# Value products of two units in a row, and experts' spreads with 128 rows

## The chip, the cores and the metric

One Trainium2 chip, eight cores. Each core has the tokens of one of two batches and returns one quarter of them; all run the same program on their own data. The metric is the device time of the slowest core, in microseconds (us). A core has TensorE (PE in the views, PEld for its weight loads), VectorE (DVE), ScalarE (ACT), GpSimd (POOL) and SyncE (SP, which here issues transfers). Matmuls write to PSUM, the other tiles lie in SBUF.

## The reference

Two layers, each an attention and a feed-forward part with a modulated layer norm in front and a gated sum behind. The change touches the first attention and the experts of the second layer.

```python
# layer 0: decayed attention, 16 heads of 8 channels, 1024 tokens
scores = einsum('bqhd,bkhd->bhqk', q, k) * scale
scores = scores * exp(-alpha * |i - j|)
attn = softmax(scores, axis=-1)
out = einsum('bhqk,bkhd->bqhd', attn, v) @ Wo.T + bo
# layer 1: 8 experts, two per token with weights w, and a shared one
a1 = gelu(einsum('th,efh->etf', x, Wu) + bu)
y = einsum('etf,ehf->eth', a1, Wd) + bd
out = einsum('te,eth->th', w, y) + 0.1 * (gelu(x @ sWu.T + sbu) @ sWd.T + sbd)
```

## The kernel before

The program is written engine by engine: each stage is a block in which every engine has its own list of instructions, in the order written, and semaphores order them against each other. A wait holds up all that stands behind it on that engine.

**Decayed attention** (`decayed_attention`, about 61 to 240 us). The 16 heads are taken in four sets of four, and each set in 32 units: 128 units in all. A group is eight units (one pair of query blocks, `c`); within a group `s` counts from 0 to 7. Per unit `k` TensorE makes plain scores (`scores`, L1019) ahead; VectorE multiplies them by the decay and takes the row maximum (L1161); GpSimd subtracts the maximum (L944). Ten units later (`LAG`), as unit `b`, TensorE puts scores with tokens as rows into PSUM: in the first two units of a group by turning what VectorE made (`turn`, L1032), in the six others by a product of their own (`across`, L1068). ScalarE takes the exponential into SBUF (`exps`, L1180, two per unit, one for each half `e`), and two units later (`BEHIND`) TensorE multiplies by the values (`values`, L1098: four heads side by side, 128 rows x 32 columns each, in two passes, so eight records). `lines` (L951 to L965), `turn_lines` (L1042), `put_lines` (L1121 and L1186) and `spread` (L977) bring the maxima of a group to the products of `across`. At the end of a group ScalarE saves the sums (`save`, L1190).

Two rings hold this together. `tiles` are three halves of PSUM banks for turned scores, and a unit uses two of them (a group's lines use one); `after(pe, z.emptied, tile_of(b, 1) - 2)` in `across` waits until the half three tiles back has been read. `probsT` holds the exponentials of `PROBS` = 3 units; `after(act, z.pv_done, b + 1 - PROBS)` in `exps` waits until the value products of the unit that lies `PROBS` back are done. The order on TensorE is written out at the end of its list: `weights(b)`, `scores(k + 2)`, `rest_of_weights(b)`, `values(b - 2)`.

The shapes of TensorE's array differ: 64 (or 51) rows x 128 columns in L1019 and L1068, 128 x 128 in L1032 and L1042, 128 x 32 in L1098.

**Attention's output** (`attention_output`, 240 to 267 us) turns and projects the sums, adds them to x on VectorE (L1316) and makes two layer norms. GpSimd clears `rwT_full` and `sel_r` (128 rows, fp32r; L1264 and L1265), copies the 24-row `sel_e` into it (L1266) and subtracts three sets of weights from their rounded values (`low_weights`, L1244). `sel_e` was made by GpSimd at the end of attention (`gating_constants`, L619): row a x 8 + e is one in the 128 columns of expert e, for each of three parts a.

**Experts** (`experts`, `expert_sums`, 517 to 564 us). After a layer norm the gating's weights lie as three bf16 parts of eight rows in `rwT` (24 rows; L1415 and L1416 copy them). `spread_own(e)` (L2627) multiplies 24 rows of `sel_e` by them, which puts expert e's weight on all 128 partitions, and VectorE multiplies the gelu outputs by that (L2694). `hidden` (L2615) and `add` (L2622) are the up and down products, `bd` (L2641) the bias product. GpSimd scales the bias (L2679) and the two steps of the shared expert (L2682).

Of the kernel before, what the change touches and what calls it, by code (L numbers as in the profile page):

```python
# [7 lines left out]
F32 = mybir.dt.float32  # L8
BF16 = mybir.dt.bfloat16
F32R = mybir.dt.float32r  # L10
ALU = mybir.AluOpType
# [105 lines left out]
def build(nc, att_in, ffn_in, mix_in, exp_in, row_in, x_in, out):  # L117
# [4 lines left out]
    with ctx:  # L122
# [19 lines left out]
        m.one_at_e = sb("one_at_e", [P, TILE])  # L142
        m.sel_e = sb("sel_e", [NPART * E, E, P], BF16)
        m.mod = sb("mod", [P, 2 * 6 * B])
# [44 lines left out]
        with nc.sbuf_tensor("ffn_tile", [P, FFN_W], F32) as m.ffn, nc.sbuf_tensor("raw", [P, NG * QB, P], F32) as m.raw:  # L189
            with nc.sbuf_tensor("attention_arena", [P, 34976], F32) as m.arena:  # L190
                load_and_constants(m)
                hC = m.arena[:, 0:N]
                modulated(m)
                mod = Modulation(m)
                layer_norm(m, LayerNorm(m, m.xC, hC, m.scale1(0, 1, 0), m.shift(0, 0, 0), tmp=2 * N, mod=mod),
                           meanwhile=lambda pool: attention_constants(m, pool), loaded=m.x_loaded)
                head_projections(m, hC, mod)
                decayed_attention(m, mod)
            feed_forward(m, mod)
# [385 lines left out]

HELD, PROBS = 2 * (HG - 1) * 2 * P + T, 3
AFTER_AT, BEFORE_AT = (0, 3 * 2 * P, 5 * 2 * P), (None, 0, 2 * P, 3 * 2 * P)
# [21 lines left out]
def gating_constants(m, pool):  # L609


    nc, step = m.nc, m.pool.on(pool)
    nc.gpsimd.memset(m.causal[:, :], 0.0)
    nc.gpsimd.memset(m.one_at_e[:, :], 0.0)
    step(nc.gpsimd.memset(m.sel_e[:, :, :], 0.0))
    step(nc.gpsimd.affine_select(out=m.causal[:, :], in_=m.causal[:, :], compare_op=ALU.is_ge, fill=NEG,
                                 base=0, pattern=[[-1, P]], channel_multiplier=1))
    for part in range(NPART):
        step(nc.gpsimd.affine_select(out=m.sel_e[:, :, :], in_=m.sel_e[:, :, :], compare_op=ALU.not_equal,  # L619
                                     fill=1.0, base=-part * E, pattern=[[-1, E], [0, P]],  # L620
                                     channel_multiplier=1))
    nc.gpsimd.iota(m.countdown[:, :], pattern=[[-1, E]], base=E, channel_multiplier=0,
                   allow_small_or_imprecise_dtypes=True)
    nc.gpsimd.memset(m.one_at_e[:, E:E + 1], 1.0)
    step(nc.gpsimd.tensor_copy(m.causal16[:, :], m.causal[:, :]))


# [193 lines left out]
def decayed_attention(m, mod):  # L821
# [51 lines left out]
    with nc.Block() as block:  # L873
# [131 lines left out]
        def _(pe):  # L1005
# [98 lines left out]
            for k in range(UNITS + LAG + BEHIND):  # L1104
# [7 lines left out]
                if 0 <= k - LAG < UNITS:  # L1112
                    rest_of_weights(k - LAG)
                if 0 <= k - LAG - BEHIND:
                    values(k - LAG - BEHIND)

# [130 lines left out]
def attention_output(m, mod, tmp, norms):  # L1247
# [12 lines left out]
    with nc.Block() as block:  # L1260
        @block.gpsimd
        def _(pool):
            step = m.pool.on(pool)
            nc.gpsimd.memset(m.rwT_full.bitcast(F32)[:, :], 0.0)  # L1264
            step(nc.gpsimd.memset(m.sel_r.bitcast(F32)[:, :], 0.0))  # L1265
            nc.gpsimd.tensor_copy(m.sel_r[0:NPART * E, :], m.sel_e.rearrange("p e c -> p (e c)"))  # L1266
            low_weights(m, pool, FIRST_SPLIT, z.w_high)
# [1228 lines left out]
def experts(m):  # L2496


    nc = m.nc
    with ExitStack() as stack:  # L2500
        def tile(name, width, dt=F32):
            return stack.enter_context(nc.sbuf_tensor(name, [P, width], dt))

        m.x_own = m.xC[:, LEAD:N]
        m.hC, m.arena = tile("ex_h", OWN), tile("ex_tmp", 6144)
        m.rwTf, m.rwT = tile("rwTf", OWN)[0:NPART * E, :], tile("rwT16", OWN, BF16)[0:NPART * E, :]
        norm = LayerNorm(m, m.x_own, m.hC, m.scale1(1, 4, 0), m.shift(1, 3, 0), tmp=0, tokens=OWN, arena=tile("ex_norm", 512))
        expert_sums(m, m.arena, norm, TopTwoGating(m, tile("ex_gating", 1024)))
# [62 lines left out]
def expert_sums(m, tmp, norm, gating):  # L2571
# [3 lines left out]
    nc = m.nc  # L2575
    names = ("up", "gelu", "spread", "shared_scaled", "scaled", "used", "biased", "added", "stored", "sbd")
    z = semaphores(m.sem, "ex_", names)
# [31 lines left out]
    with nc.Block() as block:  # L2609
        @block.tensor  # L2610
        def _(pe):
# [14 lines left out]
            def spread_own(e):  # L2626
                nc.tensor.matmul(wB[e % 2], m.sel_e[:, e, :], m.rwT[:, 0:OWN], start=True, stop=True).then_inc(z.spread, 1)  # L2627

# [11 lines left out]
            spread_own(1)  # L2640
            nc.tensor.matmul(acc, m.l("bd")[0:NPART * E, :], m.rwTf[:, :], start=False, stop=False)  # L2641
            for c in range(PER_E, STEPS + LAG):
# [10 lines left out]
        def _(act):  # L2653
# [13 lines left out]
            for c in range(GELUS_FIRST):  # L2667
                activate(c)
            gating.finish_on_scalar(act)
            for c in range(GELUS_FIRST, STEPS):  # L2670
                activate(c)
            act.wait_ge(z.sbd, 1)
            act.wait_ge(z.used, STEPS)
            nc.scalar.activation(yb, acc, ACT.Identity, bias=sbd).then_inc(z.biased, 1)  # L2674

        @block.gpsimd
        def _(pool):
            pool.wait_ge(m.exp_loaded, 16)
            nc.gpsimd.tensor_scalar(sbd, m.l("sbd"), SHARED, None, ALU.mult).then_inc(z.sbd, 1)  # L2679
            for c in range(PER_E):  # L2680
# [78 lines left out]
```

## Time and profile before

| | us |
|---|---|
| median of 3 runs (565.62 to 593.43) | 575.48 |
| the profiled execution | 565.7 |
| its span, slowest core (core 1) | 563.9 |
| decayed attention, core 1, first `across` to last copy | 61 to 240 |
| attention's output | 240 to 267 |
| experts | 518 to 564 |

| engine | busy us | share of the span |
|---|---|---|
| PE | 467.1 | 83% |
| DVE | 418.8 | 74% |
| ACT | 364.3 | 65% |
| POOL | 249.3 | 44% |

A profile is one execution on the chip, recorded on every core; unless a core is named, rows are those of core 1. Times run from the span's start. Ends of matmuls are modelled: a record lasts longer than the time for which it holds the array, so the pace is read from the starts.

### The profile page before, as it was taken

To read this page: it belongs to the slowest core of one execution; us is meant where nothing else is said; L and a number is where in the kernel's file an instruction comes from. 1 tells how busy PE (TensorE), PEld (TensorE's weight loads), DVE (VectorE), ACT (ScalarE), POOL (GpSimd) and SP (SyncE) were. 2 spreads that over 40 slices of the span, in tenths; PEclk is the share of its full clock that TensorE was granted. 3 is DMA by queue.
4 is the path that set the end of the run, shared out by engine and by line. 5 is a ranking of instruction groups with operands and counts; after the bars stand their busy time and mean duration, and the time that the engine had idled before them with its cause. 6 is when DMAs were issued, how large, how long until landed. Compare 5 with 4: busy or idle time off the path is not lost. (4 is left out here: it accounts for less than half of the span.)

```text
span 563.9 us, 10120 instructions; the slowest of 8 cores (558.0 to 563.9 us)
## 1 busy us (share of the span) xinstructions
PE 467.1 (83%) x3452; PEld 287.9 (51%) x3452; DVE 418.8 (74%) x880; ACT 364.3 (65%) x649; POOL 249.3 (44%) x440
## 2 busy tenths in 40 slices
PE   3916998999999999876899899789879856547897
PEld 2601443434433443355688675558665645436675
DVE  4589987998999898267788646647789799994523
ACT  4571787888888888855632460467377499983642
POOL 4257888688678768460000000004203398970200
PEclk9965999999999999999999999989999787997999
DMA  5047834854330000000000000000090000000000
GB/s 146 15 104 202 257 93 116 249 191 134 105 87 1 3 2 2 2 1 1 1 1 0 1 1 2 0 1 0 2 342 1 0 2 0 0 3 0 1 0 10
DMA packets 9444, 29.29 MB, mean 52 GB/s; under 512 B 2480, under 2 KB 3376, under 8 KB 9008
## 3 DMA queue, kind: packets, MB, share of 16 engines
q1 hardware_dynamic: 7804, 26.33, 15.6%
q10 hardware_dynamic: 1204, 1.77, 1.1%
q0 software_dynamic: 384, 0.53, 0.4%
q8 instruction: 28, 0.46, 0.3%
q14 instruction: 24, 0.20, 0.1%
HBM read 23.38 MB, written 5.24 MB: 51 GB/s over the span
## 5 line engine op out<-in xcount | busy, mean ns | idle before, releaser
L1180 ACT ACTIVATE attention_arena<-bank 128x512 f32<-128x512 f32 x256 | 140.7, 596 | 37.5 <-PE bank L1032 29.0
L1161 DVE CUSTOM_DVE_ANT_0 attention_arena<-bank,attention_arena 128x1024 f32<-128x1024 f32 x128 | 149.6, 1221 | 6.4 <-PE bank L1019 5.9
L944 POOL TENSOR_TENSOR attention_arena<-attention_arena 128x256 f32<-128x256 f32 x128 | 76.7, 613 | 24.6 <-DVE attention_arena L1161 23.4
L1098 PE MATMUL bank<-attention_arena 128*32 128x256 f32 x1024 | 81.6, 391 | 0.4 <-ACT attention_arena L1180 0.2
L1976 POOL TENSOR_TENSOR scaled_low<-ffn_tile,scaled_high 128x512 fp32r<-128x512 f32 x8 | 10.4, 1296 | 141.5 <-ACT scaled_high L2038 141.5
L1019 PE MATMUL bank<-attention_arena 64*128 64x512 bf16 x256 | 51.3, 399 | 19.9 <-DMA attention_arena<-k_parts 14.0
L2491 POOL TENSOR_TENSOR mixer_arena<-mixer_arena 128x1536 f32<-128x1536 f32 x15 | 51.5, 3442 | 6.0 <-ACT mixer_arena L2419 6.0
L114 PE MATMUL bank<-ident 128*128 128x128 f32 x340 | 44.9, 284 | 0.1
L114 PEld LDWEIGHTS bank<-ident 128*128 128x128 f32 x340 | 42.9, 200 | 3.4 <-issue 2.4
L1068 PE MATMUL bank<-attention_arena 51*128 51x256 bf16 x384 | 37.7, 274 | 2.8 <-ACT attention_arena L1180 1.3
L1032 PE MATMUL bank<-ident,attention_arena 128*128 128x128 f32 x256 | 38.2, 283 | 0.0
L1098 PEld LDWEIGHTS bank<-attention_arena 128*32 128x32 f32 x1024 | 20.3, 108 | 34.6 <-ACT attention_arena L1180 23.2
L2433 ACT ACTIVATE bank<-mixer_arena 128x1024 f32<-128x1024 f32 x32 | 34.5, 1111 | 4.1 <-DVE mixer_arena L2473 4.1
L1032 PEld LDWEIGHTS bank<-ident,attention_arena 128*128 128x128 f32 x256 | 27.2, 141 | 15.8 <-ACT attention_arena L1180 12.4
L1068 PEld LDWEIGHTS bank<-attention_arena 51*128 51x128 bf16 x384 | 11.0, 94 | 44.1 <-ACT attention_arena L1180 32.5
L2375 PE MATMUL bank<-ident,mixer_arena 128*128 128x128 f32 x64 | 11.6, 310 | 25.7 <-DVE mixer_arena L2473 25.7
L2465 DVE CUSTOM_DVE_ANT_0 mixer_arena<-bank,mixer_arena 128x768 f32<-128x768 f32 x32 | 30.6, 958 | 2.3 <-ACT bank L2433 0.9
L1019 PEld LDWEIGHTS bank<-attention_arena 64*128 64x128 bf16 x256 | 12.5, 94 | 32.5 <-DMA attention_arena<-q_parts 12.4
L1603 PE MATMUL bank<-rounded_rwT,rounded_sel_e 128*128 128x512 f32 x48 | 23.7, 514 | 2.2 <-ACT rounded_rwT L1416 0.9
L2694 DVE TENSOR_TENSOR ex_tmp<-ex_tmp,bank 128x512 f32<-128x512 f32 x16 | 10.3, 684 | 18.2 <-PE bank L2627 17.7
L1121 DVE CAST attention_arena<-bank 3x512 bf16<-3x512 f32 x16 | 11.0, 689 | 17.0 <-PE bank L1042 17.0
L2659 ACT ACTIVATE ex_tmp<-bank,late 128x256 f32<-128x256 f32 x36 | 14.7, 474 | 13.4 <-PE bank L2615 13.3
(388 smaller groups left out, 1007.4 us busy)
## 6 DMA issues: line engine op xcount, KB each, us to landing
late<-exp_w SPq DMA_DIRECT2D x1, 4694.5 KB, 17.4
attention_arena<-q_parts SPq DMA_DIRECT2D x32, 96.0 KB
ffn_tile<-ffn_w SPq DMA_DIRECT2D x1, 3072.0 KB, 14.5
attention_arena<-before_folded SPq DMA_DIRECT2D x8, 144.0 KB
attention_arena<-k_parts SPq DMA_DIRECT2D x24, 48.0 KB
att_tile<-att_w SPq DMA_DIRECT2D x1, 1037.0 KB, 8.0
attention_arena<-q_parts SPq DMA_DIRECT2D x16, 64.0 KB
attention_arena<-q_folded SPq DMA_DIRECT2D x7, 144.0 KB
```

The costliest lines, as they stand in the source:

```text
L114: m.nc.tensor.matmul(out[:, 0:P], m.ident[:, :], m.ident[:, :], start=True, stop=True)
L944: nc.gpsimd.tensor_tensor(own(k), own(k), t.rowmax[:, k % 32:k % 32 + 1].broadcast_to([P, 2 * P]), ALU.subtract).then_inc(z.lowered, 1)
L1019: mm = nc.tensor.matmul(score[k % 2][:, h * SUP:(h + 1) * SUP], t.q[g % 2][rows, e, u % 2, i * P:(i + 1) * P], t.k[g % 2][rows, e, u % 2, ...
L1032: mm = nc.tensor.transpose(tile[:, (2 * q + i) * P:(2 * q + i + 1) * P], own(k)[:, s * P:(s + 1) * P], m.ident[:, :])
L1068: mm = nc.tensor.matmul(tiles[tile_of(b, e) % 3][:, q * 2 * P:(q + 1) * 2 * P], t.kf[g % 2][rows, q, keys:keys + P], t.qf[rows, g % 2, q, ...
L1098: mm = nc.tensor.matmul(pv[32 * h:32 * (h + 1), :], t.vstat[g % 2][:, j, h, :], t.probsT[:, b % PROBS, h // 2, h % 2, :], start=(s == 0), ...
L1161: nc.vector.tensor_tensor_reduce(weighted(k), score[k % 2][:, :], t.decay[:, start:start + T], 1.0, NEG, ALU.mult, ALU.max, t.rowmax[:, k ...
L1180: nc.scalar.activation(t.probsT[:, b % PROBS, e].rearrange("p q t -> p (q t)"), tiles[tile_of(b, e) % 3], ACT.Exp).then_inc(z.emptied, 1)
L1603: return m.nc.tensor.matmul(out, m.sel_r[:, e * P:(e + 1) * P], m.rwT_full[:, s * SUP:(s + 1) * SUP], start=True, stop=True)
L2433: nc.scalar.activation(dA[h][:, :], t.span[:, h, :], ACT.Exp, scale=t.A[:, h * DS + n:h * DS + n + 1]).then_inc(z.decayed, 1)
L2465: nc.vector.tensor_tensor_reduce(g, dA[h][:, 0:LEAD], g, 1.0, 0.0, ALU.mult, ALU.add, t.carry[:, at:at + 1]).then_inc(z.folded, 1)
L2491: ins = nc.gpsimd.tensor_tensor(t.g[:, n % GB, :, FEW:T], over_halves(t.Bs[:, n % BB, FEW:T]), t.u[:, :, FEW:T], ALU.mult)
```

## The change

Three things change. `values` are issued for two units behind each other, in every odd unit, and `PROBS` becomes 4 (the arena grows by the fourth buffer). `sel_e` is gone: `sel_r`, with 128 rows, is made directly by a function `expert_rows`, in `attention_output` and again at the start of the experts' block. The experts' spreads and the bias product use all 128 rows, in fp32r and fp32, with the rows beyond 24 cleared; ScalarE waits for the first scaling of the shared expert (which GpSimd does behind the clearing) before it copies the gating's weights.

```diff
-HELD, PROBS = 2 * (HG - 1) * 2 * P + T, 3
+HELD, PROBS = 2 * (HG - 1) * 2 * P + T, 4
...
 def gating_constants(m, pool):
...
-    step(nc.gpsimd.memset(m.sel_e[:, :, :], 0.0))
...
-    for part in range(NPART):
-        step(nc.gpsimd.affine_select(out=m.sel_e[:, :, :], in_=m.sel_e[:, :, :], compare_op=ALU.not_equal,
-                                     fill=1.0, base=-part * E, pattern=[[-1, E], [0, P]],
-                                     channel_multiplier=1))
...
+def expert_rows(m, pool):
+    nc, step = m.nc, m.pool.on(pool)
+    rows = m.sel_r[:, :].rearrange("p (e c) -> p e c", e=E)
+    step(nc.gpsimd.memset(m.sel_r.bitcast(F32)[:, :], 0.0))
+    for part in range(NPART):
+        step(nc.gpsimd.affine_select(out=rows, in_=rows, compare_op=ALU.not_equal, fill=1.0, base=-part * E,
+                                     pattern=[[-1, E], [0, P]], channel_multiplier=1))
...
-                if 0 <= k - LAG - BEHIND:
-                    values(k - LAG - BEHIND)
+                last = k - LAG - BEHIND
+                if last > 0 and last % 2:
+                    values(last - 1)
+                    values(last)
...
 def attention_output(m, mod, tmp, norms):
...
-            step(nc.gpsimd.memset(m.sel_r.bitcast(F32)[:, :], 0.0))
-            nc.gpsimd.tensor_copy(m.sel_r[0:NPART * E, :], m.sel_e.rearrange("p e c -> p (e c)"))
+            expert_rows(m, pool)
             low_weights(m, pool, FIRST_SPLIT, z.w_high)
...
 def experts(m):
...
-        m.rwTf, m.rwT = tile("rwTf", OWN)[0:NPART * E, :], tile("rwT16", OWN, BF16)[0:NPART * E, :]
+        m.rwTf_full, m.rwT_full, m.sel_r = tile("rwTf", OWN), tile("rwTr", OWN, F32R), tile("ex_sel", E * P, F32R)
+        m.rwTf, m.rwT = m.rwTf_full[0:NPART * E, :], m.rwT_full[0:NPART * E, :]
...
-                nc.tensor.matmul(wB[e % 2], m.sel_e[:, e, :], m.rwT[:, 0:OWN], start=True, stop=True).then_inc(z.spread, 1)
+                nc.tensor.matmul(wB[e % 2], m.sel_r[:, e * P:(e + 1) * P], m.rwT_full[:, :], start=True,
+                                 stop=True).then_inc(z.spread, 1)
...
-            nc.tensor.matmul(acc, m.l("bd")[0:NPART * E, :], m.rwTf[:, :], start=False, stop=False)
+            nc.tensor.matmul(acc, m.l("bd"), m.rwTf_full[:, :], start=False, stop=False)
...
             for c in range(GELUS_FIRST):
                 activate(c)
+            act.wait_ge(z.shared_scaled, 1)
             gating.finish_on_scalar(act)
...
         def _(pool):
+            nc.gpsimd.memset(m.rwT_full.bitcast(F32)[:, :], 0.0)
+            nc.gpsimd.memset(m.rwTf_full[:, :], 0.0)
+            expert_rows(m, pool)
             pool.wait_ge(m.exp_loaded, 16)
-            nc.gpsimd.tensor_scalar(sbd, m.l("sbd"), SHARED, None, ALU.mult).then_inc(z.sbd, 1)
+            nc.gpsimd.tensor_scalar(sbd, m.l("sbd"), SHARED, None, ALU.mult)
```

## Rows read from the trace of the kernel before

**Rows 1.** The spans of the cores: us from first to last instruction, TensorE's granted clock.

```profile
core 0: 560.1 us, clock 0.959
core 1: 563.9 us, clock 0.952
```

**Rows 2.** Waits, 100 to 220 us: engine, tile, line, awaited work: us, times, longest.

```profile
PEld bank L1068 <- ACT attention_arena L1180: 20.8, 48, 0.4
...
PEld bank L1068 <- POOL attention_arena L977: 2.4, 3, 0.8
```

**Rows 3.** Timeline of PE, 144.7 to 146.3: start, length, engine, line, tiles, count, idle.

```profile
144.48 0.40 PE L1098 MATMUL bank<-attention_arena 128*32 128x256 f32 x4
144.84 0.39 PE L1068 MATMUL bank<-attention_arena 51*128 51x256 bf16 x4
145.07 0.38 PE L1019 MATMUL bank<-attention_arena 64*128 64x512 bf16 x2
145.38 0.64 PE L1098 MATMUL bank<-attention_arena 128*32 128x256 f32 x8
145.98 0.39 PE L1068 MATMUL bank<-attention_arena 51*128 51x256 bf16 x4
```

**Rows 4.** Timeline of ACT around the same unit.

```profile
144.19 0.60 ACT L1180 ACTIVATE attention_arena<-bank 128x512 f32<-128x512 f32 x1
...
145.33 0.60 ACT L1180 ACTIVATE attention_arena<-bank 128x512 f32<-128x512 f32 x1
```

**Rows 5.** Timeline of PE, 148.5 to 153.9: the two turned units of a group.

```profile
149.37 1.10 PE L1032 MATMUL bank<-ident,attention_arena 128*128 128x128 f32 x8
...
150.72 0.40 PE L1042 MATMUL bank<-ident,attention_arena 128*128 128x128 bf16 x4
151.05 0.64 PE L1098 MATMUL bank<-attention_arena 128*32 128x256 f32 x8
151.62 0.66 PE L1032 MATMUL bank<-ident,attention_arena 128*128 128x128 f32 x4
...
153.69 0.39 PE L1068 MATMUL bank<-attention_arena 51*128 51x256 bf16 x4
```

**Rows 6.** Timeline of PE in the experts, 537 to 540: a spread between other products.

```profile
537.30 1.03 PE L2622 MATMUL bank<-ex_tmp,late 128*128 128x256 f32 x4
538.26 0.28 PE L2627 MATMUL bank<-rwT,sel_e 24*128 24x256 bf16 x1
538.47 1.13 PE L2615 MATMUL bank<-ex_h,late 128*128 128x256 f32 x4
```

**Rows 7.** Timeline of PE, 272 to 275: products of 512 fp32r columns in a row.

```profile
272.24 0.39 PE L105 MATMUL bank<-scaled_n_low,kp_high 128*128 128x512 f32 x1
272.47 0.39 PE L106 MATMUL bank<-scaled_n_high,kp_high 128*128 128x512 f32 x1
```

**Rows 8.** Timeline of PE, 88 to 92: scores that wait for keys.

```profile
91.31 0.39 PE L1019 MATMUL bank<-attention_arena 64*128 64x512 bf16 x2 [1.80 <-DMA attention_arena<-k_parts]
```

**Rows 9.** Line 619: ns min/median/max, first and last start in us, shapes.

```profile
L619 POOL TENSOR_SCALAR_AFFINE_SELECT sel_e<-sel_e x3: 1081/1081/1082, 228.6 to 231.1; 24x1024 bf16<-24x1024 bf16 x3
```

**Rows 10.** Groups by line: busy us, mean ns, idle before, who ended it.

```profile
L635 POOL TENSOR_SCALAR_AFFINE_SELECT sel_n<-sel_n 96x256 bf16<-96x256 bf16 x48 | 19.3, 403 | 7.4 <-POOL sel_n L633 0.6 <-POOL sel_n L635 0.5
```

**Rows 11.** Timeline of POOL, 239.5 to 254: the start of attention's output.

```profile
241.91 1.03 POOL L1266 CAST rounded_sel_e<-sel_e 24x1024 fp32r<-24x1024 bf16 x1
...
247.53 2.33 POOL L1244 TENSOR_TENSOR vp_low<-ffn_tile,vp_high 128x1024 fp32r<-128x1024 f32 x1
```

**Rows 12.** Timeline of DVE, 239.5 to 254: the two additions to x.

```profile
247.98 2.43 DVE L1316 SCALAR_TENSOR_TENSOR xC<-ffn_qkv,gate,xC 128x512 f32<-128x512 f32 x1
251.11 0.75 DVE L1316 SCALAR_TENSOR_TENSOR xC<-ffn_qkv,gate,xC 128x512 f32<-128x512 f32 x1 [0.70 <-ACT ffn_qkv L1334]
```

**Rows 13.** Timeline of POOL, 516 to 531: the start of the experts.

```profile
517.99 0.23 POOL L2679 TENSOR_SCALAR small<-late 128x1 f32<-128x1 f32 x1 [12.79 <-POOLq L2359]
526.60 3.10 POOL L2682 TENSOR_SCALAR ex_tmp<-ex_tmp 128x512 f32<-128x512 f32 x2 [8.38 <-ACT ex_tmp L2659]
```

More of the change, by code:

```diff
@@ L142, in build @@
         m.one_at_e = sb("one_at_e", [P, TILE])
-        m.sel_e = sb("sel_e", [NPART * E, E, P], BF16)
         m.mod = sb("mod", [P, 2 * 6 * B])
@@ L189, in build @@
         with nc.sbuf_tensor("ffn_tile", [P, FFN_W], F32) as m.ffn, nc.sbuf_tensor("raw", [P, NG * QB, P], F32) as m.raw:
-            with nc.sbuf_tensor("attention_arena", [P, 34976], F32) as m.arena:
+            with nc.sbuf_tensor("attention_arena", [P, 36000], F32) as m.arena:
                 load_and_constants(m)
@@ L612, in gating_constants @@
     nc, step = m.nc, m.pool.on(pool)
-    nc.gpsimd.memset(m.causal[:, :], 0.0)
     nc.gpsimd.memset(m.one_at_e[:, :], 0.0)
-    step(nc.gpsimd.memset(m.sel_e[:, :, :], 0.0))
+    step(nc.gpsimd.memset(m.causal[:, :], 0.0))
     step(nc.gpsimd.affine_select(out=m.causal[:, :], in_=m.causal[:, :], compare_op=ALU.is_ge, fill=NEG,
                                  base=0, pattern=[[-1, P]], channel_multiplier=1))
-    for part in range(NPART):
-        step(nc.gpsimd.affine_select(out=m.sel_e[:, :, :], in_=m.sel_e[:, :, :], compare_op=ALU.not_equal,
-                                     fill=1.0, base=-part * E, pattern=[[-1, E], [0, P]],
-                                     channel_multiplier=1))
     nc.gpsimd.iota(m.countdown[:, :], pattern=[[-1, E]], base=E, channel_multiplier=0,
@@ L1262, in _ @@
         def _(pool):
-            step = m.pool.on(pool)
             nc.gpsimd.memset(m.rwT_full.bitcast(F32)[:, :], 0.0)
-            step(nc.gpsimd.memset(m.sel_r.bitcast(F32)[:, :], 0.0))
-            nc.gpsimd.tensor_copy(m.sel_r[0:NPART * E, :], m.sel_e.rearrange("p e c -> p (e c)"))
+            expert_rows(m, pool)
             low_weights(m, pool, FIRST_SPLIT, z.w_high)
@@ L2575, in expert_sums @@
     nc = m.nc
-    names = ("up", "gelu", "spread", "shared_scaled", "scaled", "used", "biased", "added", "stored", "sbd")
+    names = ("up", "gelu", "spread", "shared_scaled", "scaled", "used", "biased", "added", "stored")
     z = semaphores(m.sem, "ex_", names)
@@ L2671, in _ @@
                 activate(c)
-            act.wait_ge(z.sbd, 1)
+            act.wait_ge(z.shared_scaled, 1)
             act.wait_ge(z.used, STEPS)
```

## The prediction

> **What bounds the kernel now.** I read the spans of the cores first. The profiled execution took 565.7 us; its slowest core, core 1, spans 563.9 and core 0 560.1 [rows 1], so 1.8 us lie around the span. Then I looked for the stage that the first half of the change touches, decayed attention (about 61 to 240 us), and asked in the view of waits and in the timeline what sets its pace, because the share of busy time does not tell: TensorE (PE), VectorE (DVE) and ScalarE (ACT) are all busy for most of it.
>
> In the waits from 100 to 220 us the largest one of TensorE is that of the score products of other tokens (L1068) for the exponentials (L1180): 48 times, 0.4 us at a time [rows 2]. The timeline shows the loop behind it. In a plain unit TensorE runs L1068 at 144.84, the plain scores (L1019) at 145.07, the value products (L1098) at 145.38, and the next L1068 at 145.98 [rows 3]: 0.23 + 0.31 + 0.60 = 1.14 us. On ScalarE the exponential of the unit before starts at 144.19 and takes 0.60, so it ends at 144.79; L1068 starts 0.05 later, at 144.84, and the first exponential of its own unit at 145.33 [rows 4]. That is 0.65 + 0.49 = 1.14 us, a closed ring. It exists because three halves of PSUM hold turned scores (`tiles`) and a unit fills two of them: `across(b)` must wait for the first exponential of unit b - 1, and nobody can run further ahead. The reader is to see that both times agree: TensorE's own work in such a unit is only 0.03 us shorter than the ring. The value products alone hold TensorE 0.57 us (151.05 to 151.62, where the next product waits for nobody) [rows 5], so its work is 0.23 + 0.31 + 0.57 = 1.11 us.
>
> The ring governs six units of each group of eight. In the two others (`turn`, L1032) TensorE is the limit: 149.37 to 153.69, 4.32 us for two units [rows 5]. A group takes 4.32 + 6 x 1.14, less 0.03 at its end, 11.13 us.
>
> **Value products in pairs.** Nothing is removed: the same matmuls run, but the even unit (0, 2, ... of a group) has none and the odd one has those of units b - 3 and b - 2. Behind them on TensorE's queue stands `across(b + 1)`, and behind that the exponentials of unit b + 1.
>
> A pair's length is not in the trace. One unit's products are two passes, the second 0.24 us behind the first (144.48, where the first half started at 145.38 - 1.14 = 144.24) [rows 3]. A second unit adds two passes of 0.22 (four equal passes of 256 columns take 1.03 in the experts, (1.03 - 0.38) / 3) [rows 6] to 0.24: 0.43 to 0.48, and I take 0.45, as the weights of the second are loaded ahead. So a pair holds TensorE 0.57 + 0.45 = 1.02 us.
>
> Odd unit: 0.23 + 0.31 + 1.02 = 1.56 us from `across` to `across`; the ring (1.14) has long closed, so TensorE is late by 0.42 and ScalarE idles. Even unit: TensorE is done after 0.45 us (the next product has the scores' shape, see below), but its next `across` needs this unit's own first exponential, so the ring again takes 1.14. Two plain units take 2.70 in place of 2.28: +0.42. The pair just ahead of the turned units takes 2.70 in place of 1.14 + 1.11: +0.45. The time won in the even unit cannot be used, as there is no fourth half of PSUM; the fourth buffer that is added lies behind the exponentials, in `probsT`, and only keeps them from waiting for the later value products.
>
> Turned units: the first loses its 0.57 us of value products, and the lines product (L1042) runs into the next turn without a change of the array's shape. Such a change costs about 0.09: scores of 512 columns are followed by value products after 0.31 [rows 3], but equal products of 512 columns follow each other after 0.23 [rows 7]. So 0.33 (150.72 to 151.05) becomes 0.24; the second unit gets the pair, +0.45. Sum: -0.57 - 0.09 + 0.45 = -0.21.
>
> The Trainium skill (TensorEngine Tiling (Array Packing), Key Properties) says that a change of the tiling mode drains TensorE. The trace agrees, with 0.31 against 0.23, and by this rule alone pairs should win: that is the first rival, with its 551 us, against 579.9 by the ring.
>
> A group: 0.42 + 0.42 + 0.45 - 0.21 = +1.08 us. Fifteen groups give 16.2. The last one has no scores left, its odd units are shorter by 0.31, and counts 0.5. In four of the groups TensorE waits for the copied lines (L977; three such waits, 2.4 us, from 100 to 220) [rows 2]; the later TensorE hides some 0.25 of each, -1.0. Together +15.7 us; with passes at the bounds and the turned units 0.1 either way, 14.0 to 16.8. Core 1 also waits 1.80 us for the second group of keys, at 91.31 in the third group [rows 8]. By then TensorE would be about 3 us later, so this wait vanishes on that core (0 to -1.8): -1.8.
>
> **The constants of the experts.** At the end of attention GpSimd (POOL) loses a memset and three selects of 1.08 us [rows 9]: nothing, as nobody in that stage waits for them. In `attention_output` the copy of 1.03 us at 241.91 [rows 11] gives way to three selects on 128 rows. Nearest rows: 1.08 us for 24 x 1024 [rows 9], and 0.403 for 96 x 256, which is 1.61 for 1024 columns [rows 10]. I take 1.08, the nearer in columns, with 0.14 between two ((231.1 - 228.6) / 2 - 1.08): 3.7 in place of 1.0, 2.7 us later (to 4.1). Queued behind are the three subtractions of `low_weights`; the last would run from 250.2 to 252.5 in place of 247.53 to 249.86 [rows 11]. Its readers are the products of the next stage, behind two layer norms, so for them it is covered. But VectorE is not: the addition to x at L1316 took 2.43 us when it met that subtraction at 247.98, and 0.75 at 251.11, when GpSimd was done [rows 12]. Now the second one at 251.11 meets it, waits until 252.5 or, if the first addition pushes GpSimd back, 253.2, and ends 1.2 to 2.0 us later. The layer norm's statistics stand behind it on VectorE. I take +1.6; bounds 0 and 2.5.
>
> The Trainium skill (GPSIMD Engine Reference, Key points) says that GpSimd shares its SBUF interfaces with VectorE and that instructions with two SBUF inputs contend; the trace agrees, 2.43 against 0.75; without it the sum would lose the 1.6 and read 578.3.
>
> **Experts.** GpSimd now has three memsets and three selects at the stage's start, at most six times 1.22, 7.3 us; the first scaling of the shared expert starts at 526.60, 8.6 us after GpSimd's first work at 517.99 [rows 13], which covers them; what sticks out would delay the first down products by as much. ScalarE's new wait is for that scaling, done at 526.60 + 3.10 / 2 = 528.15; the copies behind it come after the turned parts of the gating, which VectorE delivers later still. The bias product has more rows and the same columns: nothing. The norm's VectorE work of one column could meet a select (at most 1.1 us): +0.5, 0 to 1.5.
>
> The spreads get 128 rows in fp32r. Now a spread starts 0.31 behind the last product (537.30 + 1.03 - 0.38 = 537.95 to 538.26), and 0.21 later the next follows, whose second pass starts at 538.79 (three passes of 0.22 before its end less 0.38) [rows 6]: 0.84 us. With one shape: 0.22, then 0.19 (between 0.23 / 2, if 256 columns cost half of 512 [rows 7], and 0.22, the pace of the products around it), then 0.22: 0.63. So -0.21 for seven spreads and -0.3 for the first two with the bias product, -1.8 us; TensorE has no idle time there, so it counts in full. Bounds -2.4 (0.11 in place of 0.19) and 0.
>
> **Sum.** 15.7 - 1.8 + 1.6 + 0.5 - 1.8 = +14.2. Core 1 stays the slowest at 578.1 (core 0: 560.1 + 16.0 = 576.1), and 579.9 us with what lies around the span. Against 565.7 that is +2.5%. The profiled run is at the low end of the three (565.62, 575.48, 593.43), 9.8 below their median; a median that lies as far above 579.9 would read 589.7.
>
> **Rivals.** *Faster: TensorE alone sets the pace.* If the waits of rows 2 are only TensorE's order seen from outside, two plain units come to 0.45 + 1.56 = 2.01 us, a group to 4.11 + 3 x 2.01 = 10.14 in place of 11.13, and with the +0.3 of the other terms the time is 565.7 - 15 + 0.3 = 551. For it: TensorE is never idle by more than 0.03 in a plain unit. Against it: L1068 follows the exponential by the same 0.05 in every plain unit. It decides whether an even unit takes less than 1.14. Chance 0.08.
>
> *No change: the odd unit's delay is taken back.* If two units together still take 2.28, as TensorE needs only 2.01, what is left is the turned units, 16 x -0.21, and +0.3: 562.6. It needs a free half of PSUM, which the code does not show. A weaker form, half the delay taken back, gives about 572. Together 0.25.
>
> *Slower as summed*, 575.5 to 586.5: 0.65; slower still (a pair with full drains inside, or the median above): 0.02.
>
> The likeliest case's own range is 575.5 (565.7 + 14.0 - 1.8 - 2.4) to 586.5 (565.7 + 16.8 + 2.5 + 1.5). For 8 in 10 it is widened to the half-absorbed case and to the raised median: 569 to 590. About 2% is what a measurement of this kernel can tell from no change; 577.0 is that border, and a fifth of the likeliest case lies under it. So slower 0.8 x 0.65 + 0.02 = 0.54, within 2% 0.25 + 0.13 = 0.38, faster 0.08.
>
> **What would show it.** Groups of eight at 12.2 us between two copies at L1190 (now 11.13); `across` to `across` alternating 1.56 and 1.14; more idle time of ScalarE ahead of L1180; the second L1316 at about 2 us; spreads 0.2 behind the product in front of them. An even unit shorter than 1.14, or a pair shorter than 0.95, would prove the sum wrong.

## The result, and the profile after

The changed kernel is slower: the ratio of its time to that of before is 1.0248, with a 95% interval of 1.0181 to 1.0316. It is clear of no change; whether the loss is above or below 2% is not settled. The medians of all four runs of each are 586.1 and 572.8 us. Ratios here and below leave out the runs in which a whole die was slow, but some that are left have two cores at a lower clock in the experts (on cores 4 and 5 of the profiled execution these take 44.1 us, from the first shared product to the end, in place of 38.0). That execution took 581.9 us, 580.0 of them on core 2, the slowest; rows of the changed kernel are those of core 2 unless a core is named.

The spans of the cores, which answer to [rows 1]:

```profile
core 0: 573.3 us, clock 0.958
core 1: 575.8 us, clock 0.946
core 2: 580.0 us, clock 0.944
```

The page's groups of the attention, before (L1180, L1098) and after (its lines stand five to seven further down: L1103 was L1098, L1187 was L1180, L1073 was L1068), then the waits from 100 to 230 us, which answer to [rows 2]:

```profile
L1180 ACT ACTIVATE attention_arena<-bank 128x512 f32<-128x512 f32 x256 | 140.7, 596 | 37.5 <-PE bank L1032 29.0
L1098 PE MATMUL bank<-attention_arena 128*32 128x256 f32 x1024 | 81.6, 391 | 0.4 <-ACT attention_arena L1180 0.2
```

```profile
L1187 ACT ACTIVATE attention_arena<-bank 128x512 f32<-128x512 f32 x256 | 140.8, 596 | 46.7 <-PE bank L1037 27.2
L1103 PE MATMUL bank<-attention_arena 128*32 128x256 f32 x1024 | 70.5, 394 | 0.0
```

```profile
PEld bank L1073 <- ACT attention_arena L1187: 41.3, 60, 0.9
```

The value products took less of TensorE: 70.5 us busy, where the page of before had 81.6. What the pairs save is real. But the wait of the products of other tokens for the exponential has grown from 20.8 us in 48 waits [rows 2] to 41.3 in 60, over a window 10 us longer, and ScalarE's idle time ahead of its exponentials from 37.5 to 46.7 us. TensorE is busy for a shorter time and waits for longer.

The plain units, in the timeline of PE (start, length, line, tiles, count, idle time in front and its releaser), to set beside [rows 3]; the view ends at 152.3 and counts only two of the four records of its last line:

```profile
149.52 0.39 PE L1073 MATMUL bank<-attention_arena 51*128 51x256 bf16 x4 [0.53 <-ACT attention_arena L1187]
149.75 0.38 PE L1024 MATMUL bank<-attention_arena 64*128 64x512 bf16 x2
150.06 1.07 PE L1103 MATMUL bank<-attention_arena 128*32 128x256 f32 x16
151.06 0.39 PE L1073 MATMUL bank<-attention_arena 51*128 51x256 bf16 x4
151.30 0.38 PE L1024 MATMUL bank<-attention_arena 64*128 64x512 bf16 x2
152.21 0.28 PE L1073 MATMUL bank<-attention_arena 51*128 51x256 bf16 x2 [0.53 <-ACT attention_arena L1187]
```

The odd unit, with the pair, runs from 149.52 to 151.06: 1.54 us. The even unit has nothing to do after the scores of 151.30 and still ends at 152.21, because its next product waits for its own first exponential: 1.15, the 1.14 of the ring with rounding. Two units take 2.69 in place of 2.28.

The turned units, which answer to [rows 5]:

```profile
156.43 1.09 PE L1037 MATMUL bank<-ident,attention_arena 128*128 128x128 f32 x8
...
157.78 0.40 PE L1047 MATMUL bank<-ident,attention_arena 128*128 128x128 bf16 x4
158.01 0.61 PE L1037 MATMUL bank<-ident,attention_arena 128*128 128x128 f32 x4
...
159.46 1.07 PE L1103 MATMUL bank<-attention_arena 128*32 128x256 f32 x16
160.47 0.39 PE L1073 MATMUL bank<-attention_arena 51*128 51x256 bf16 x4
```

They take 4.04 us (156.43 to 160.47) in place of 4.32. Here TensorE sets the pace, and the pair gains 0.28. A group shows in ScalarE's timeline, from one save (L1197) to the next:

```profile
148.52 0.39 ACT L1197 ACTIVATE raw<-bank 128x256 f32<-128x256 f32 x1 [0.37 <-PE bank L1103]
...
160.60 0.38 ACT L1197 ACTIVATE raw<-bank 128x256 f32<-128x256 f32 x1 [0.37 <-PE bank L1103]
```

It is 12.08 us against 11.12, on all eight cores; the four groups that wait for copied lines take 12.33 against 11.49, and the last interval 8.27 against 7.90 (11.02 on core 2, see the last section). Core 0 takes 177.4 us from the first save to the last, against 164.3 before.

VectorE and GpSimd in `attention_output` (L1316 is now L1321, L1244 now L1251), which answer to [rows 11, 12]:

```profile
264.35 2.87 DVE L1321 SCALAR_TENSOR_TENSOR xC<-ffn_qkv,gate,xC 128x512 f32<-128x512 f32 x1
267.48 2.50 DVE L1321 SCALAR_TENSOR_TENSOR xC<-ffn_qkv,gate,xC 128x512 f32<-128x512 f32 x1 [0.26 <-ACT ffn_qkv L1339]
```

```profile
258.36 3.57 POOL L629 TENSOR_SCALAR_AFFINE_SELECT rounded_sel_e<-rounded_sel_e 128x1024 fp32r<-128x1024 f32 x3 [0.15 <-POOL rounded_sel_e L627]
...
264.32 2.35 POOL L1251 TENSOR_TENSOR kp_low<-ffn_tile,kp_high 128x1024 fp32r<-128x1024 f32 x1
266.62 2.80 POOL L1251 TENSOR_TENSOR vp_low<-ffn_tile,vp_high 128x1024 fp32r<-128x1024 f32 x1
```

Both additions now meet a subtraction: 2.87 and 2.50 in place of 2.43 and 0.75. Measured from the last save, the second ends after 14.26 us (11.76 + 2.50), where it ended after 12.51 (11.76 + 0.75): 1.75 later.

The experts' spreads, which answer to [rows 6]:

```profile
562.30 1.03 PE L2628 MATMUL bank<-ex_tmp,late 128*128 128x256 f32 x4
562.98 0.47 PE L2633 MATMUL bank<-rwTr,ex_sel 128*128 128x256 f32 x1
563.28 1.02 PE L2621 MATMUL bank<-ex_h,late 128*128 128x256 f32 x4
```

The record of the spread starts 0.03 behind the last pass of the product in front of it. That pass starts at 562.95 and the second pass of the product behind at 563.50: 0.55 us in place of 0.84. TensorE has no gap left there.

VectorE and GpSimd in the layer norm at the experts' start, before on core 1, then after (L429 was L430):

```profile
519.95 0.16 DVE L430 SCALAR_TENSOR_TENSOR small<-ex_norm,small 128x1 f32<-128x1 f32 x1
```

```profile
537.54 0.70 DVE L429 SCALAR_TENSOR_TENSOR small<-ex_norm,small 128x1 f32<-128x1 f32 x1
```

```profile
537.14 3.57 POOL L629 TENSOR_SCALAR_AFFINE_SELECT ex_sel<-ex_sel 128x1024 fp32r<-128x1024 f32 x3
```

The instruction of one column starts beside the first select and takes 0.70 us in place of 0.16; it ends 0.01 behind that select, on all eight cores. From the turned products in front of this norm (L388, before L389) to the first shared product it takes 6.4 us in place of 5.85, again on all eight.

**The difference between the two profiled executions** comes to 16.1 us, 563.9 on core 1 against 580.0 on core 2. Up to the first save it is +2.4 (73.1 and 75.5 us; the eight cores scatter over 71.3 to 74.5 before and 72.2 to 76.0 after). From first to last save it is +13.9 (166.3 and 180.2): 13.1 for the pairs by core 0, -1.9 for core 1's wait for keys [rows 8], which no core shows after, and +2.8 because core 2's last group ran at half of TensorE's clock (last section). The rest, from the last save, is -0.3. It hides stretches of lower clock: core 1 of before had lost 3.3 us there against its core 0 (324.5 and 321.2), with a granted clock of 0.50 from 375 to 377 and from 443 to 447 us, and core 2 of after 1.0 against its core 0 (324.3 and 323.3). On core 0 alone the change costs 13.3 us: -1.9 up to the first save, +13.1 to the last, +2.1 behind it.

### The profile page after: what moved, and what is told of

It is laid out like the page before. It is cut to its first block and busy times, and to the rows that moved or that the text cites. A ratio compares the mean times of both kernels' runs of the same rounds, so it can differ in the third digit from the quotient of the medians.

```text
span 580.0 us, 10128 instructions; the slowest of 8 cores (572.3 to 580.0 us)
## 1 busy us (share of the span) xinstructions
PE 458.2 (79%) x3452; PEld 293.8 (51%) x3452; DVE 420.5 (72%) x880; ACT 364.3 (63%) x649; POOL 253.8 (44%) x444
## 5 line engine op out<-in xcount | busy, mean ns | idle before, releaser
L1187 ACT ACTIVATE attention_arena<-bank 128x512 f32<-128x512 f32 x256 | 140.8, 596 | 46.7 <-PE bank L1037 27.2
L1981 POOL TENSOR_TENSOR scaled_low<-ffn_tile,scaled_high 128x512 fp32r<-128x512 f32 x8 | 10.4, 1295 | 142.3 <-ACT scaled_high L2043 142.3
L1103 PE MATMUL bank<-attention_arena 128*32 128x256 f32 x1024 | 70.5, 394 | 0.0
L1024 PE MATMUL bank<-attention_arena 64*128 64x512 bf16 x256 | 51.5, 400 | 18.2 <-DMA attention_arena<-k_parts 11.8
L1073 PE MATMUL bank<-attention_arena 51*128 51x256 bf16 x384 | 38.3, 278 | 26.8 <-ACT attention_arena L1187 25.9
L1073 PEld LDWEIGHTS bank<-attention_arena 51*128 51x128 bf16 x384 | 11.0, 94 | 65.1 <-ACT attention_arena L1187 60.8
L114 PEld LDWEIGHTS bank<-ident 128*128 128x128 f32 x340 | 41.2, 194 | 4.5 <-issue 3.5
L114 PE MATMUL bank<-ident 128*128 128x128 f32 x340 | 43.4, 278 | 0.0
L1103 PEld LDWEIGHTS bank<-attention_arena 128*32 128x32 f32 x1024 | 27.3, 111 | 30.1 <-ACT attention_arena L1187 12.3
L640 POOL TENSOR_SCALAR_AFFINE_SELECT sel_n<-sel_n 96x256 bf16<-96x256 bf16 x48 | 19.5, 406 | 7.4 <-POOL sel_n L638 0.6
L2478 DVE TENSOR_TENSOR_SCAN mixer_arena<-bank,mixer_arena 128x256 f32<-128x256 f32 x32 | 22.2, 735 | 0.0
## 6 DMA issues: line engine op xcount, KB each, us to landing
ffn_tile<-ffn_w SPq DMA_DIRECT2D x1, 3072.0 KB, 15.7
```

The lines of the kernel that those rows point to most:

```text
L114: m.nc.tensor.matmul(out[:, 0:P], m.ident[:, :], m.ident[:, :], start=True, stop=True)
L1024: mm = nc.tensor.matmul(score[k % 2][:, h * SUP:(h + 1) * SUP], t.q[g % 2][rows, e, u % 2, i * P:(i + 1) * P], t.k[g % 2][rows, e, u % 2, ...
L1073: mm = nc.tensor.matmul(tiles[tile_of(b, e) % 3][:, q * 2 * P:(q + 1) * 2 * P], t.kf[g % 2][rows, q, keys:keys + P], t.qf[rows, g % 2, q, ...
L1103: mm = nc.tensor.matmul(pv[32 * h:32 * (h + 1), :], t.vstat[g % 2][:, j, h, :], t.probsT[:, b % PROBS, h // 2, h % 2, :], start=(s == 0), ...
L1187: nc.scalar.activation(t.probsT[:, b % PROBS, e].rearrange("p q t -> p (q t)"), tiles[tile_of(b, e) % 3], ACT.Exp).then_inc(z.emptied, 1)
```

## The experiments

The theory is the ring: TensorE's product of other tokens, the unit's first exponential, and TensorE again, closed by three halves of PSUM. One rival says that TensorE's own order of work sets the pace, another that the constants hold the loss.

**One unit at a time, the rest of the change kept.**

```diff
-HELD, PROBS = 2 * (HG - 1) * 2 * P + T, 4
+HELD, PROBS = 2 * (HG - 1) * 2 * P + T, 3
...
-                last = k - LAG - BEHIND
-                if last > 0 and last % 2:
-                    values(last - 1)
-                    values(last)
+                if 0 <= k - LAG - BEHIND:
+                    values(k - LAG - BEHIND)
```

> The changed kernel with the value products of one unit at a time again and three buffers of turned scores; the constants and the experts stay changed. Theory of the ring (the pairs cost the time): groups of eight between two saves go back to 11.12 us (11.49 where the copied lines are waited for), the attention from first to last save to 164.4 us; what is left of the change is the second addition to x in attention_output (+1.8) and the shorter spreads (seven times -0.29, and -0.28 for the first two: -2.3), so about 565 us in a run like the one of 565.6 before, ratio 0.999 (0.99 to 1.01). Rival, the constants hold the loss: the groups go back, but the time stays above 575, because the later GpSimd work in attention_output and the experts' start cost what the spreads save and more.

Measured: ratio to before 1.0011 (0.9917 to 1.0105). Groups are back at 11.12 and 11.49, core 0 takes 164.3 us from first to last save, and the second addition still takes 2.48 us. So the pairs hold the loss: without them the time is that of before, within some 5 us either way. That the rest of the change nearly cancels is read from the traces (+1.75 in `attention_output`, +0.54 in the norm, -2.0 in the spreads, see below); the ratio is too coarse to show it. One thing I had not expected: seven cores wait for the second group of keys, and on six of them the second interval between saves is 4 us or more longer than on core 0. The profile of before had a wait of 1.8 us on core 1 and of 1.3 on core 7. Core 3:

```profile
92.11 0.39 PE L1024 MATMUL bank<-attention_arena 64*128 64x512 bf16 x2 [3.60 <-DMA attention_arena<-k_parts]
```

With such waits core 3 takes 169.6 us from the first save to the last. The pace of its groups is that of core 0; only its second interval is longer (16.52 in place of 11.26).

**A pair in the turned units only.**

```diff
-                if last > 0 and last % 2:
+                if last % QB == QB - 1 and last >= 0:
                     values(last - 1)
+                if last >= 0 and last % QB != QB - 2:
                     values(last)
```

> Value products one unit at a time in the units of the ring, and a pair in the second of the two turned units, the first having none; four buffers, all the rest as in the changed kernel. Theory of the ring: a pair costs only where the ring cannot make up for it; in the turned units, where TensorE is the limit, it gains what the changed kernel showed there, 4.32 - 4.04 = 0.28 us a group. Groups of 10.84 us in place of 11.12, fourteen or fifteen of them: 4.1 us less than with one unit at a time, ratio to before 0.992. Rival, TensorE's longest stretch without scores is what hurts (the turned exponentials or VectorE starve): groups stay at 11.1 or grow by the 0.4 us of a pair, and the time is no better than one by one.

Measured: ratio 0.9907 (0.9833 to 0.9981), groups of 10.84. The pair gains where TensorE is the limit and there alone. The four groups that wait for copied lines stayed at 11.49, though: their gain goes into that wait, so the attention is 2.1 us shorter and not 4.1 (162.2 on core 2 of the next kernel, which has the same attention and no wait for keys on that core, against 164.3). The ratio lies nearly on the forecast, but its interval is too wide to tell 2.1 from 4.1.

**The rows after the subtractions.** The same kernel with the order of GpSimd's work in `attention_output` turned round.

```diff
+            low_weights(m, pool, FIRST_SPLIT, z.w_high)
             nc.gpsimd.memset(m.rwT_full.bitcast(F32)[:, :], 0.0)
             expert_rows(m, pool)
-            low_weights(m, pool, FIRST_SPLIT, z.w_high)
```

> As the pair in the turned units, and in attention_output GpSimd makes the rows of the experts after the subtractions of low_weights and not ahead of them. Theory that the second addition to x met GpSimd's later subtraction: it takes 0.75 us again in place of 2.50, the statistics behind it start 1.8 us earlier, and the time is 1.8 us under that of the pair in the turned units, ratio to before 0.989. Rival, the addition meets whatever GpSimd does then (the selects now stand there): it stays above 2 us, and the time with it. Third, the rows now come too late for the spreads of the next stage: a new wait of TensorE on them.

Measured: 564.1 us median of six runs, ratio 0.9831 (0.9785 to 0.9877), the fastest of all the kernels here and faster than before; the interval does not settle whether by 2%. Against before the traces explain some 3.6 us, 0.6% (2.1 in the attention, 2.0 in the spreads, less 0.5 in the norm). The rest of the 1.7% is not explained: the runs of before that stand against these took 569.9 us and more, while its profiled execution took 565.6. The additions (L1322 in this kernel) and GpSimd beside them:

```profile
242.64 0.74 DVE L1322 SCALAR_TENSOR_TENSOR xC<-ffn_qkv,gate,xC 128x512 f32<-128x512 f32 x1
245.77 0.75 DVE L1322 SCALAR_TENSOR_TENSOR xC<-ffn_qkv,gate,xC 128x512 f32<-128x512 f32 x1 [2.39 <-ACT ffn_qkv L1340]
```

```profile
240.46 2.36 POOL L1252 TENSOR_TENSOR vp_low<-ffn_tile,vp_high 128x1024 fp32r<-128x1024 f32 x1
...
244.74 3.97 POOL L629 TENSOR_SCALAR_AFFINE_SELECT rounded_sel_e<-rounded_sel_e 128x1024 fp32r<-128x1024 f32 x3 [0.15 <-POOL rounded_sel_e L627]
```

Both take 0.75 us, the first too, which took 2.43 already before. The second starts 0.07 us before the first select ends and is not held up; the second select, which starts beside it, takes 1.49 in place of 1.09. So turning the order round frees the addition. That a select never holds VectorE up does not follow (see the last section). The turned products of the next layer norm (L388) start 19.70 us after the last save, against 21.31 in the changed kernel: 1.6 earlier, about the forecast 1.8. The ratio fell by 0.0076, some 4 us, but its interval overlaps that of the kernel with the rows ahead. A wait for the rows does not show.

**Pairs, and waits by halves of PSUM.**

```diff
-                after(pe, z.emptied, tile_of(b, 1) - 2)
-                for q in range(2):
-                    for e in range(2):
-                        rows = slice(KT * e, KT * e + FOLDED)
+                for e in range(2):
+                    after(pe, z.emptied, tile_of(b, e) - 2)
+                    rows = slice(KT * e, KT * e + FOLDED)
+                    for q in range(2):
...
-                        if q == 1:
-                            mm.then_inc(z.filled, 1)
+                    mm.then_inc(z.filled, 1)
```

> The changed kernel, its pairs kept; the score products of other tokens go half by half, each half waiting only for the exponential that frees its own half of PSUM, so that the first half may start before the unit ahead has had its first exponential. The products of the two halves no longer run beside each other, which costs TensorE about 0.21 us a unit. Theory of the ring: the even unit becomes shorter than 1.14 although TensorE has more to do, an even and an odd unit together take about 2.56 (from the second half's wait) in place of 2.68, groups 11.8 us. Rival, TensorE's own work sets the pace: both grow by 0.21, 3.1 us together and groups of about 13.3.

Measured: one run of 584.0 us, groups of 12.07. Neither number came out. The timeline of PE on core 2 (value products are L1102 here):

```profile
152.47 0.40 PE L1073 MATMUL bank<-attention_arena 51*128 51x256 bf16 x4
152.70 0.38 PE L1024 MATMUL bank<-attention_arena 64*128 64x512 bf16 x2
152.92 0.38 PE L1073 MATMUL bank<-attention_arena 51*128 51x256 bf16 x2
153.61 0.28 PE L1073 MATMUL bank<-attention_arena 51*128 51x256 bf16 x1 [0.31 <-ACT attention_arena L1186]
...
154.15 1.07 PE L1102 MATMUL bank<-attention_arena 128*32 128x256 f32 x16
```

The first half of the odd unit does start early, at 152.92, in the middle of the even unit. But the second half waits for the same exponential as before, 1.14 us behind the even unit's first product (152.47 to 153.61), and the pair stands behind the second half. My 2.56 had missed this. The run speaks against TensorE's own work as the limit, whose forecast was 3.1, but weakly: in the even unit the four products still go out in 0.23 us (152.47 to 152.70), and only the odd unit had more work, ahead of its wait.

**Short exponentials, in pairs and one by one.** Two kernels, which leave out half of the weights, the second with one unit at a time as above.

```diff
+    nc.gpsimd.memset(t.probsT[:, :, :, :, :], 1.0)
...
-                    nc.scalar.activation(t.probsT[:, b % PROBS, e].rearrange("p q t -> p (q t)"),
-                                         tiles[tile_of(b, e) % 3], ACT.Exp).then_inc(z.emptied, 1)
+                    nc.scalar.activation(t.probsT[:, b % PROBS, e].rearrange("p q t -> p (q t)")[:, 0:2 * P],
+                                         tiles[tile_of(b, e) % 3][:, 0:2 * P], ACT.Exp).then_inc(z.emptied, 1)
```

> The changed kernel, pairs kept, each exponential of the turned scores over 256 of its 512 columns (the other 256 keep the value 1.0 from a fill at the stage's start, so half of the weights are left out). The same matmuls run. Theory of the ring: the ring through the exponential shortens with it. A ScalarE copy of 256 columns takes 0.37 where one of 512 takes 0.60, so the even unit falls from 1.14 to about 0.91, the odd one stays at 1.54 (TensorE), groups from 12.08 to about 11.4 us. Rival, TensorE's own order sets the pace: the exponentials' length changes nothing, 12.08.

> Value products one unit at a time, three buffers, and the same short exponentials (half of the weights are left out). If the ring alone held a plain unit at 1.14, it now falls to TensorE's own 1.11, groups from 11.12 to about 10.95. If VectorE's reductions, which start 1.145 us behind each other in the plain units, hold it as well, it stays at 1.14 and groups at 11.1. If TensorE's own work were much shorter than the sum of its rows, units of 1.0 or less.

Measured, in pairs (L1074 is the product of other tokens, core 2):

```profile
148.12 0.39 PE L1074 MATMUL bank<-attention_arena 51*128 51x256 bf16 x4 [0.31 <-ACT attention_arena L1188]
148.35 0.38 PE L1025 MATMUL bank<-attention_arena 64*128 64x512 bf16 x2
148.66 1.07 PE L1104 MATMUL bank<-attention_arena 128*32 128x256 f32 x16
149.67 0.39 PE L1074 MATMUL bank<-attention_arena 51*128 51x256 bf16 x4
...
150.59 0.39 PE L1074 MATMUL bank<-attention_arena 51*128 51x256 bf16 x4 [0.32 <-ACT attention_arena L1188]
```

The even unit falls to 0.92 us (149.67 to 150.59), the odd one stays at 1.55, groups take 11.44. TensorE's work is the same as in the changed kernel; only the exponential is shorter, and the even unit with it, by 0.22 where 0.23 was forecast. The ring is shown. One by one, plain units take 1.11 (1.14 right behind the turned ones) and groups 11.02, where 10.95 was forecast: the 1.11 of TensorE's own rows, 0.03 under the ring. VectorE, whose reductions follow each other by 1.145 in the plain units of before, does not hold them at 1.14.

**Pairs with three buffers.**

```diff
-HELD, PROBS = 2 * (HG - 1) * 2 * P + T, 4
+HELD, PROBS = 2 * (HG - 1) * 2 * P + T, 3
```

> The changed kernel with its pairs, but three buffers of turned scores' exponentials as before. The exponential of an odd unit b writes the buffer of unit b - 3, whose products are the first of the pair that stands behind its own scores: it starts at about 1.1 us after the unit's first product in place of 0.49, and the next unit's first product at about 1.85 in place of 1.54. Theory: an odd unit of 1.85, 3.0 us for two, groups of about 13.0 us. Rival, the fourth buffer changes nothing since ScalarE idles anyway: 1.54 and groups of 12.08.

Measured: one run of 599.6 us; odd units of 1.90, groups of 13.26. A new wait, from 100 to 230 us on core 2:

```profile
ACT attention_arena L1187 <- PE bank L1103: 38.1, 40, 1.4
```

The exponentials wait for the value products, as forecast and 0.05 a unit more. So the fourth buffer is worth some 17 us to the pairs, and yet it gains nothing over one by one: it takes away a wait that only the pairs make.

**Spreads of 24 rows.**

```diff
-                nc.tensor.matmul(wB[e % 2], m.sel_r[:, e * P:(e + 1) * P], m.rwT_full[:, :], start=True,
+                nc.tensor.matmul(wB[e % 2], m.sel_r[0:NPART * E, e * P:(e + 1) * P], m.rwT[:, 0:OWN], start=True,
```

> The changed kernel, only the spreads of the experts take 24 of the 128 rows again, now of the fp32r constants. In the changed kernel a spread takes 0.55 us out of TensorE (from the last pass of the product in front of it, 562.950, to the second pass of the product behind it, 563.499, on core 2), before it was 0.84. Theory of the shape (a product of other rows cannot run into its neighbours): back to about 0.84 for each of seven spreads, the experts 2.0 us longer than in the changed kernel. Rival, the type: fp32r beside fp32r products is what runs on without a gap, 24 rows or 128: 0.55, and the 128 rows brought nothing.

Measured, on core 3:

```profile
560.80 1.03 PE L2628 MATMUL bank<-ex_tmp,late 128*128 128x256 f32 x4
561.76 0.38 PE L2633 MATMUL bank<-rwTr,ex_sel 24*128 24x256 f32 x1
562.07 1.13 PE L2621 MATMUL bank<-ex_h,late 128*128 128x256 f32 x4
```

From spread to spread it takes 3.96 us (561.76, and the next at 565.72), in the changed kernel 3.57 (562.98 to 566.55). With 24 rows a spread again starts 0.31 behind the product in front, the product behind 0.31 after that, and that product's first pass takes 0.32 (0.22 between later ones): 0.94 us in all, more than the 0.84 of the bf16 spread. There are six such spreads, not the seven of the forecast, and the first two cost 0.39 more together: from the first shared product to the end each core takes 40.7 us, against 38.0 on six cores of the changed kernel, 2.7 more where 2.0 was forecast. So it is the shape that costs, and 128 rows what gains; fp32r by itself loses 0.1. The Trainium skill (TensorEngine Tiling (Array Packing), Key Properties) says that a change of the tiling mode drains TensorE; these rows agree, with 0.31 on either side of the 24-row product and no gap beside the 128-row one.

**Not tried.** The second group's loads could go out before SyncE's wait for the stores of the folded keys, which would shorten the wait for keys. They write columns of the arena from which those stores read, so the wait cannot simply be moved. Whether another layout would do it stays open.

## Why the prediction was right, and where its sizes were off

**The ring.** Right, and it decided the sign. `across` to `across` alternates 1.54 and 1.14 (1.56 and 1.14 were forecast); the short exponentials moved the even unit alone, and by their own length.

**The pair.** 1.02 was forecast; the timeline of after has 1.00 (150.06 to 151.06). Two plain units, 2.68 in most places, cost 0.40 more, not 0.42, the pair ahead of the turned units 0.43, not 0.45.

**The turned units.** -0.21 was forecast, -0.28 came; 0.04 of the rest lies in the turn behind the lines product, which holds TensorE 0.55 us in place of 0.59. With that a group costs 0.96 and not 1.08: 0.40 + 0.40 + 0.43 - 0.28 = 0.95. The term of 15.7 for the attention is the step that was mis-sized: 13.1 us from first to last save, and 0.9 for the units before the first save (on core 1, six intervals from `across` to `across` take 12.6 in place of 11.7), 14.0 together, at the very bound that the text gave. Most of the miss is 15 x 0.12 = 1.8.

**Core 1's wait for keys.** It vanished as forecast. But I took it for a property of core 1, and of one size: core 7 of the same profile waits 1.3 us, and with one unit at a time seven cores wait, one of them until its interval is 5.3 us longer than core 0's. What the pairs cost thus depends on the run: against core 3 of the kernel with one unit at a time (169.6 us) the changed kernel's 177.4 is only 7.8 more. The prediction had bounds of 0 and -1.8 there; the lower one was too near.

**`attention_output`.** +1.6 forecast, +1.75 measured, and by the mechanism named: the second addition meets the last subtraction, and turning the order round takes it away.

**The experts.** The memsets and selects take 5.1 us (0.31 + 0.31 + 0.95 + 3.57), under the 7.3 of the bound, and nobody waits for their results. +0.5 for the norm came, by the mechanism named: the instruction of one column meets a select, and the first shared product comes 0.54 later behind the norm's turned products on all eight cores. The spreads were mis-sized twice. The sum, like the two expectations above that use it, counted seven of them and the first two, but the trace has eight in all, six and the first two. Each gains 0.29 where 0.21 was forecast, and the first two 0.28. Together that is -2.0 where -1.8 was forecast; with the right count -0.21 would have given -1.6, so the two errors partly cancelled. From the first shared product to the end it takes 38.0 us in place of 40.1. A spread of full shape costs TensorE only its own pass, 0.11 us (0.55 less two passes of 0.22), the bound of the text and not its 0.19, and the product behind it is as quick in its first pass as in the others.

**The sum.** 579.9 against 581.9 for the profiled execution, but not by the same terms. Those that the text named came to 12.4 us (14.0 - 1.9 + 1.75 + 0.5 - 2.0), 1.8 under its 14.2. Against that stand 2.8 us of a lower clock on core 2 and 1.5 more up to its first save (2.4 less 0.9), less 0.5 in the rest, which were not in it at all. On core 0, for which the text gave 576.1, 573.3 came. That the ratio, 1.025, comes out at the +2.5% of the text is in part luck.

**The rivals.** "TensorE alone sets the pace" falls with the short exponentials: with TensorE's work unchanged the time followed the exponential. "The odd unit's delay is taken back" falls with the even unit at 1.14 in every group.

## What to carry to other kernels

In this kernel a ring of an engine, a buffer and another engine sets the pace, and there work that is moved behind other work to save changes of shape is paid in full in one turn of the ring and saves nothing in the next; the same pair gained 0.28 us a group in the units in which TensorE was the limit. So find per unit, not per stage, who is waited for, and make the edit only there. And ask of a reordered helper engine not only who waits for its results, but whose instructions now run beside which of its own: here the order of two blocks on GpSimd was worth 1.6 us.

## What the runs showed that was not expected

**A half clock in the last group.** TensorE's granted clock fell to half, 1.2 in place of 2.4 GHz, on core 2 alone, in the last units of the attention. Core 2, then core 1, of the changed kernel (window: its length, busy us of PE, PEld, DVE, ACT and POOL, then the granted clock, the DMA share and GB/s):

```profile
244.00:248.00 4.00, 2.66 (x40) 0.89 (x32) 0.56 (x3) 3.34 (x8) 0.00 (x0) 1.00 0.01 2
248.00:252.00 4.00, 3.10 (x26) 0.97 (x28) 0.00 (x0) 2.45 (x6) 0.00 (x0) 0.53 0.00 0
```

```profile
248.00:252.00 4.00, 3.25 (x55) 1.35 (x53) 0.00 (x0) 3.57 (x7) 0.00 (x0) 1.00 0.00 0
```

The last group took 11.02 us in place of 8.27. Ahead of the fall, the value products came in pairs with idle time between them (2.66 us busy of 4.00), on core 1 as well (2.51), whose clock stayed at 1.00. In the profiled execution of before no core shows it, nor in the other kernels with pairs and four buffers; with pairs and three buffers three cores have a last group longer than 9.5 us (10.4 to 11.8), and two more a longer group ahead of it (14.8 in place of 12.4). That the pairs bring it on was not shown. A like event lies later: in the layer norm of the feed-forward stage, about 130 us after the last save, products of 512 columns (L1440, L1435 before) took 1.06 us each in place of 0.59 on cores 0 to 3 and 7 of the changed kernel, worth about 1 us, on one of eight cores with one unit at a time, on three of the fastest kernel, and on none before.

**GpSimd beside VectorE.** The first addition in `attention_output` had been held up in the kernel before too, 2.43 us [rows 12]; it takes 0.74 once GpSimd's last subtraction ends 8.8 us after the last save and not 10.5 (the addition starts at 8.6). A select holds VectorE up as well, where it starts first: the one-column instruction of the experts' norm took 0.70 us in place of 0.16. Where the addition had started first it kept its 0.75, and it was the select that took longer, 1.49 in place of 1.09. The Trainium skill (GPSIMD Engine Reference, Key points) says that GpSimd contends for its SBUF interfaces with VectorE's instructions of two SBUF inputs, as the addition is one. The traces agree, with 2.50 us beside a subtraction and 0.70 beside a select; where two instructions overlap by more than 0.2 us here, the one that started second waited. Two inputs are not the only case: a copy of eight columns behind the norm's instruction (L2561), with one input, took 0.66 in place of 0.17 beside a select, while a reciprocal of one column (L426) kept its 0.16.
